# Layer 1's logarithm for two units in one instruction, with layer 2 four units behind the arguments

## The chip, the core and the metric

The kernel runs on one core of a Trainium2 chip. A core has five engines that run side by side, each through its own list of instructions in order: TensorE (PE, matrix products into PSUM), VectorE (DVE), ScalarE (ACT, functions of one argument such as Exp and Ln), GpSimd (POOL), and SyncE (SP, which issues DMAs). They wait for one another through semaphores. The metric is the device time of one execution in microseconds (us), as the median of several runs.

## The reference, cut to what matters

There are 64 graphs of 128 nodes with 64 features, and an adjacency matrix `adj` of weights in 0 to 1, mostly zeros. Two blocks follow each other, each added to its input and normalised:

```python
# block 1, for every entry d = adj[b, i, j]
e_k = exp(-10 * (d - 0.1 * k)**2)            # k = 0 .. 149
h   = softplus(e_k @ W1 + b1) - log(2)       # 64 features: "layer 1"
w_l = softplus(h @ W2 + b2) - log(2)         # 64 features: "layer 2"
x   = layernorm(x + sum_j x[i] * w_l[i, j])
# block 2: Chebyshev terms T0 .. T3 of the graph's Laplacian L
x   = layernorm(x + sum_k T_k(L) @ x @ weight[k] + bias)
```

Softplus is log(1 + exp(z)), so that each layer needs an Exp and a Ln. A sum of Ln(1 + exp(z)) over j is the Ln of a product of (1 + exp(z)); the kernel uses this for layer 2, whose Ln is taken once for each product at the end.

## The kernel before, in words

**The long stage** (about 15 to 323 us). VectorE sorts each row of `adj` so that its nonzero entries come first, and only those are put through the two layers (zeros all give one known value). The sorted entries are packed into 9 blocks of 8 *units*, 72 units, numbered q = 0 to 71. A unit is a tile of 128 x 1024 numbers and goes through these steps:

1. PE `args` (two bfloat16 products into `Z0`): the arguments of the Exp. It reads `PT`, which holds one block's entries.
2. ACT `exp_rbf` (L321): `e` = Exp(`Z0`).
3. PE `layer1` (four products of 64 x 64 weights, in float32, into `Z1`; the trace counts them as 8).
4. ACT `exp_z1` (L327): `t` = Exp(`Z1` + b1).
5. ACT `ln_z1` (L331): `h` = Ln(1 + `t`).
6. PE `layer2` (four products again, into `Z2`).
7. ACT `exp_z2` (L337): `y` = Exp(`Z2` + b2').
8. DVE multiplies 1 + `y` into the running products `PR` (L864, L866; here called product q). `y` has two buffers, so `exp_z2(q)` waits until product q-2 is done (semaphore `s_p`).

`Z0`, `Z1` and `Z2` exist once each: `layer2(q)` can't start before `exp_z2(q-1)` has read `Z2`, and `layer1(q)` not before `exp_z1(q-1)` has read `Z1`.

The order is written out by hand. ACT's loop does, for one unit q after the other, `exp_rbf(q)`, `exp_z1(q-1)`, `exp_z2(q-3)`, `ln_z1(q-1)`. PE's *step* q is `args(q+1)`, `layer1(q)`, `layer2(q-2)`. At a block's fifth step PE also transposes the next block (`transpose_block`), and at its fourth and eighth step, from the second block on, it transposes four graphs of the Laplacian (`transpose_lap`, L558, called a *lap* here, from the tiles `stage` that POOL has scaled).

DVE's *unit* q is, in this order: now and then a copy (`evac_block`, L764, copies the next block's transposed entries to `PT`, `evac_lap` takes a lap out of PSUM), in block 0 a sum of eight graphs' degrees (`deg`, L833), in block 1 a count of zeros, up to two rounds of the sort, then product q.

POOL gathers and splits the entries of coming blocks (`gather`, `split`), turns the degrees into d^-1/2 (`degree_roots`) and scales the graphs for the laps (`scale_rows`, L1032). Near the start its order is: gather and split of block 1; `degree_roots(0)`, which waits for the degrees of DVE's unit 3; gather and split of block 2; `scale_rows(0)`, which the first lap needs.

**The end of the long stage.** `logs(o)` (L370) takes the Ln of the products of eight tiles; the eight of them are spread over ACT's last units. When the last is done, the second block of the reference runs, from about 323 us to the end. It is not touched by the change.

Of the kernel before, what the change touches and what calls it, by code (L numbers as in the profile page):

```python
# [28 lines left out]
ORDER = [3, 2, 4, 5, 6, 7, 1, 0]  # L29
# [57 lines left out]
def build(nc, x, adj, W1, b1, W2, b2, WL, biasL, c_e, c_f, out):  # L87
# [5 lines left out]
    with ctx:  # L93
        def sb(name, shape, dt=f32):
            return ctx.enter_context(nc.sbuf_tensor(name, shape, dt))
# [17 lines left out]
        dd = sb("dd", [128, BI, 2])  # L113
        dl = sb("dl", [128, BI, 2])
        e = sb("e", [128, 2, UC])
        t = sb("t", [128, UC])
        h = sb("h", [128, 2, UC])
        y = sb("y", [128, 2, UC])
        junk = sb("junk", [128, UC])
        ce = sb("ce", [128, KCH * UB * 128], mybir.dt.uint16)  # L120
# [178 lines left out]
        def _(act):  # L299
# [6 lines left out]
            def setup_layer1():  # L306
                act.wait_ge(S["s_setP"], 3)
                nc.scalar.activation(t0, PM[:, 2:3], ACT.Exp, bias=b1c[:, :]).then_inc(S["s_setA"], 1)
                act.wait_ge(S["s_setA"], 2)
                nc.scalar.activation(h0, t0, ACT.Ln, bias=1.0).then_inc(S["s_setA"], 1)  # L310

            def setup_layer2():
                act.wait_ge(S["s_setP"], 4)
                act.wait_ge(S["s_setD"], 3)
                nc.scalar.activation(tq, PM[:, 3:4], ACT.Exp, bias=b2p[:, :]).then_inc(S["s_setA"], 1)
                act.wait_ge(S["s_setA"], 4)
                nc.scalar.activation(phi0, tq, ACT.Ln, bias=1.0).then_inc(S["s_setA"], 1)

            def exp_rbf(q, k):
                act.wait_ge(S["s_arg"], q + 1)  # L320
                nc.scalar.activation(e[:, k, :], Z0[:, :], ACT.Exp).then_inc(S["s_e"], 1)  # L321

            def exp_z1(q, k, first=False):
                act.wait_ge(S["s_z1"], q + 1)
                if not first:
                    act.wait_ge(S["s_h"], q)
                nc.scalar.activation(t[:, :], Z1[:, :], ACT.Exp, bias=b1c[:, :]).then_inc(S["s_t"], 1)  # L327

            def ln_z1(q, k):
                act.wait_ge(S["s_t"], q + 1)  # L330
                nc.scalar.activation(h[:, k, :], t[:, :], ACT.Ln, bias=1.0).then_inc(S["s_h"], 1)  # L331

            def exp_z2(q, k, wait=True):
                act.wait_ge(S["s_z2"], q + 1)
                if wait:
                    act.wait_ge(S["s_p"], q - 1)
                nc.scalar.activation(y[:, k, :], Z2[:, :], ACT.Exp, bias=b2p[:, :]).then_inc(S["s_y"], 1)  # L337


            for q in range(4):  # L340
                exp_rbf(q, q % 2)
                if q == 0:
                    setup_layer1()
                if q >= 1:
                    exp_z1(q - 1, (q - 1) % 2, first=q == 1)
                if q == 1:
                    setup_layer2()
                if q >= 3:
                    exp_z2(q - 3, (q - 3) % 2, wait=False)
                if q >= 1:  # L350
                    ln_z1(q - 1, (q - 1) % 2)
            exp_rbf(4, 0)
            exp_z1(3, 1)
            exp_z2(1, 1, wait=False)
            ln_z1(3, 1)
            exp_rbf(5, 1)
            exp_z1(4, 0)
            exp_z2(2, 0)
            ln_z1(4, 0)
            with act.Fori(3, UNITS // 2 - 1) as m:  # L360
                for k in range(2):
                    exp_rbf(2 * m + k, k)
                    exp_z1(2 * m + k - 1, 1 - k)
                    exp_z2(2 * m + k - 3, 1 - k)
                    ln_z1(2 * m + k - 1, 1 - k)

            def logs(o):

# [3 lines left out]
                                     ACT.Ln).then_inc(S["s_lnp"], 1)  # L372


            for k in range(2):
                q = UNITS - 2 + k
                exp_rbf(q, k)
                exp_z1(q - 1, 1 - k)
                exp_z2(q - 3, 1 - k)
                ln_z1(q - 1, 1 - k)  # L380
                logs(ORDER[k])
            exp_z1(UNITS - 1, 1)
            exp_z2(UNITS - 3, 1)
            ln_z1(UNITS - 1, 1)
            logs(ORDER[2])
            exp_z2(UNITS - 2, 0)
            logs(ORDER[3])
# [106 lines left out]
        def _(pe):  # L494
# [46 lines left out]
                quarters(Z1, w1bd[:, 0, :], e[:, u % 2, :]).then_inc(S["s_z1"], 1)  # L541

            def layer2(q, u):
                pe.wait_ge(S["s_h"], q + 1)
                pe.wait_ge(S["s_y"], q)
                quarters(Z2, w2bd[:, :], h[:, u % 2, :]).then_inc(S["s_z2"], 1)

            def transpose_block(bk, k):
                pe.wait_ge(S["s_split"], bk + 1)
# [22 lines left out]
            def block_body(bk, k, first=False, last=False, lap=True):  # L572
                for u in range(UB):
                    q = UB * bk + u
                    if lap and u in (3, 7):
                        transpose_lap(2 * (bk - 1) + (u == 7), int(u == 7))
                    if u == 4 and not last:
                        transpose_block(bk + 1, 1 - k)
                    if u < UB - 1:
                        args(q + 1, u + 1, k)  # L580
                    elif not last:
                        pe.wait_ge(S["s_pt"], bk + 2)
                        args(q + 1, 0, 1 - k)
# [12 lines left out]
            layer2(UNITS - 2, 0)
            layer2(UNITS - 1, 1)

            for n in range(5, OCTETS - 1):
                pe.wait_ge(S["s_lnp"], n)  # L600
# [111 lines left out]
        def _(dve):  # L712
# [113 lines left out]
            for bk in range(NBLK):  # L826
                for u in range(UB):
                    q = UB * bk + u
                    if u == 2 and bk + 1 < NBLK:
                        evac_block(bk + 1)  # L830
                    if bk == 0:
                        dve.wait_ge(s_adjn[u], 16)
                        V_.tensor_reduce(deg[:, 8 * u:8 * u + 8], LT[:, 8 * u:8 * u + 8, :], AX.X, ALU.add)\  # L833
                            .then_inc(S["s_deg"], 1)
                    if bk == 1:

                        after_count()
                        V_.tensor_scalar(junk[:, :], LT[:, 8 * u:8 * u + 8, :].rearrange("p b j -> p (b j)"), 0.0,  # L838
                                         0.0, ALU.is_equal, ALU.add, accum_out=okz[:, u:u + 1]).then_inc(S["s_dz"], 1)
                    if q == 3:  # L840
                        dve.wait_ge(S["s_setP"], 5)
                        V_.tensor_scalar(C1[:, :], PM[:, 64:128], 1.0 - N * LOG2, None, ALU.add)\
                            .then_inc(S["s_setD"], 1)
                    if bk >= 1 and u in (2, 6):
                        evac_lap(2 * (bk - 1) + (u == 6))
                    if q == UNITS - 8:
                        dve.wait_ge(S["s_wl"], 8 * 16)
                        V_.tensor_scalar(wl[:, 0, :], wl[:, 0, :], 2.0, None, ALU.mult).then_inc(S["s_wl2"], 1)
                    if q == UNITS - 6:
                        kept_checks()  # L850
                    for i in range(TWO_OCTETS + 2 * q, min(TWO_OCTETS + 2 * q + 2, len(SORT_ROUNDS))):
                        sort_round(i)
                    if q == UNITS - 1:
                        check_all_but_last()

                    dve.wait_ge(S["s_y"], q + 1)
                    pieces = runs_of_unit(q)
                    for n, (r, live, tile, fresh, o) in enumerate(pieces):
                        src = y[:, q % 2, 128 * r:128 * (r + live)].rearrange("p (t m) -> p t m", m=128)
                        dst = PR[:, tile:tile + live, :]  # L860
                        if runs_done:
# [302 lines left out]
```

## Time and profile before

| | us |
|---|---|
| median of 3 runs | 432.51 (432.19 to 434.5) |
| the profiled execution, own time | 434.02 |
| its span in the profile | 431.5 |
| ACT busy | 330.8 (77%) |
| PE busy | 323.9 (75%) |
| DVE busy | 293.8 (68%) |
| POOL busy | 162.9 (38%) |
| ACT between 200 and 300 us | 100.00 of 100 |
| DVE between 80 and 120 us | 37.79 of 40 |

The span is the part of the execution that the trace covers; 2.5 us of the profiled execution lie around it. A share of the whole span averages over stages with different limits, so the last two lines say more than those above them. The granted clock of PE is given as a share of full speed: 1.00 is 2.4 GHz, 0.50 is 1.2 GHz.

### The profile page before, as it was taken

What the parts mean: (1) busy time and instruction counts of PE and PEld (TensorE: products, weight loads), DVE (VectorE), ACT (ScalarE), POOL (GpSimd) and SP (SyncE); (2) the same over time, 40 slices, a digit from 0 to 9 for tenths busy, and PEclk for the clock granted to TensorE, in tenths of its full rate; (3) what the DMA queues carried; (4) which work ended last, traced back from release to release, by engine and by line L of the source; (5) the groups of instructions that cost most, each with busy time, mean ns of one, the idle gap of its engine ahead of it and who ended that gap; (6) DMA issues with size and microseconds to landing.
All of it is one profiled execution on the core that took longest, in us unless ns stands there. A gap on an engine that the chain in (4) does not pass through costs nothing.

```text
span 431.5 us, 6661 instructions
## 1 busy us (share of the span) xinstructions
PE 323.9 (75%) x2220; PEld 145.7 (34%) x2222; DVE 293.8 (68%) x717; ACT 330.8 (77%) x384; POOL 162.9 (38%) x246
## 2 busy tenths in 40 slices
PE   1878777777697787777777777776447899999893
PEld 0312121111121122121121121121104799998892
DVE  3888999999999997445554446535344677777534
ACT  1459999979899999999999999999981333333421
POOL 2030895666434436480480500602101233335220
PEclk9858999989879989999999999999666999999997
DMA  6999610000000000000000000000000001111112
GB/s 134 224 265 271 137 41 0 2 0 1 2 0 1 2 2 1 0 2 0 2 0 2 0 2 0 0 2 1 2 0 3 1 2 26 26 24 26 27 24 49
DMA packets 29116, 14.00 MB, mean 32 GB/s; under 512 B 10328, under 2 KB 28888, under 8 KB 29086
## 3 DMA queue, kind: packets, MB, share of 16 engines
q1 hardware_dynamic: 29086, 13.60, 14.4%
q8 instruction: 19, 0.31, 0.3%
q14 instruction: 11, 0.09, 0.1%
HBM read 11.50 MB, written 2.10 MB: 32 GB/s over the span
## 4 chain that ended last, share of the span: by engine, by line
DVE 30%; ACT 23%; PE 21%; issue 20%; POOL 4%; DMA 1%; SPq 0%; ACTq 0%; DVEq 0%; POOLq 0%
PE Z L496 18%; DVE PR L866 9%; ACT t L327 8%; DVE SRT L739 6%; DVE V L736 6%; ACT y L337 5%; ACT h L331 5%; ACT V L370 2%; DVE junk L838 2%; POOL y L1116 2%; PE PM L496 2%; DVE deg L833 2%; DMA V<-in_adj 1%; ACT e L321 1%; POOL stage L1100 1%
## 5 line engine op out<-in xcount | busy, mean ns | idle before, releaser
L866 DVE SCALAR_TENSOR_TENSOR PR<-y,PR 128x128 f32<-128x128 f32 (+6 forms) x120 | 98.1, 817 | 70.4 <-ACT y L337 68.5
L496 PE MATMUL Z<-e,w1bd 64*64 64x512 f32 x576 | 83.8, 650 | 32.8 <-ACT t L327 32.6
L337 ACT ACTIVATE y<-Z,b2p 128x1024 f32<-128x1024 f32 x72 | 100.1, 1391 | 10.7 <-DVEq L870 5.7
L327 ACT ACTIVATE t<-Z,b1c 128x1024 f32<-128x1024 f32 x72 | 99.8, 1387 | 0.8 <-PE Z L496 0.8
L331 ACT ACTIVATE h<-t 128x1024 f32<-128x1024 f32 x72 | 95.8, 1331 | 0.0
L321 ACT ACTIVATE e<-Z 128x1024 f32<-128x1024 f32 x72 | 92.1, 1279 | 4.2 <-PE Z L496 4.2
L496 PE MATMUL Z<-h,w2bd 64*64 64x512 f32 x576 | 84.5, 655 | 9.6 <-ACT y L337 9.6
L496 PE MATMUL Z<-PT,ce 99*128 99x512 bf16 x144 | 46.0, 403 | 31.8 <-ACT e L321 30.0
L1043 POOL TENSOR_TENSOR LT<-LT,ie 128x512 f32<-128x512 f32 x16 | 22.1, 1383 | 62.6 <-DVE LT L769 62.1
L739 DVE MAX8 SRT<-V 128x8 f32<-128x128 f32 x166 | 39.4, 283 | 7.8 <-DMA V<-in_adj 5.6
L1032 POOL TENSOR_TENSOR stage<-LT,dinv 128x512 f32<-128x512 f32 x16 | 17.2, 1080 | 68.5 <-PE PM L558 68.5
L496 PE MATMUL Z<-wl,h 128*128 128x128 f32 x196 | 38.3, 297 | 5.6 <-ACT h L412 3.6
L496 PEld LDWEIGHTS Z<-h,w2bd 64*64 64x64 f32 x576 | 18.2, 137 | 67.4 <-issue 67.3
L496 PEld LDWEIGHTS Z<-e,w1bd 64*64 64x64 f32 x576 | 17.5, 137 | 68.2 <-issue 68.2
L496 PEld LDWEIGHTS Z<-PT,ce 99*128 99x128 bf16 x144 | 8.8, 100 | 79.4 <-ACT e L321 71.3
L219 POOL COPY D<-SRT 128x16 f32<-128x16 f32 (+6 forms) x80 | 18.2, 278 | 34.9 <-DVE SRT L739 32.1
L1100 POOL TENSOR_TENSOR stage<-stage,C 128x512 f32<-128x512 f32 x7 | 8.9, 1272 | 58.6 <-ACT stage L418 58.6
L430 ACT ACTIVATE t<-e 128x512 f32<-128x512 f32 x8 | 5.0, 630 | 33.4 <-DVE e L925 33.4
L496 PEld LDWEIGHTS Z<-wl,h 128*128 128x128 f32 x196 | 27.8, 191 | 7.5 <-ACT h L412 4.7
L736 DVE MATCH_REPLACE8 V<-SRT,V 128x128 f32<-128x128 f32 x102 | 27.4, 276 | 0.0
L496 PE MATMUL Z<-blank 128*128 128x512 bf16 x40 | 14.6, 533 | 12.8 <-DVE SRT L739 9.1
L1040 POOL TENSOR_TENSOR ie<-ident,enz 128x512 f32<-128x512 f32 x16 | 19.0, 1188 | 0.7
(132 smaller groups left out, 468.3 us busy)
## 6 DMA issues: line engine op xcount, KB each, us to landing
V<-in_adj SPq DMA_DIRECT2D x16, 256.0 KB, 5.6
LT<-in_adj SPq DMA_DIRECT2D x8, 512.0 KB, 7.7
out_y<-X SPq DMA_DIRECT2D x7, 256.0 KB, 2.6
ce<-in_c_e SPq DMA_DIRECT2D x1, 396.0 KB
out_y<-X SPq DMA_DIRECT2D x2, 128.0 KB, 1.9
ce<-in_c_e SPq DMA_DIRECT2D x1, 198.0 KB
cf<-in_c_f SPq DMA_DIRECT2D x1, 128.5 KB
wl<-in_WL SPq DMA_DIRECT2D x2, 64.0 KB
```

Of the source, the lines that this page charges most:

```text
L219: last = eng.tensor_copy(D[:, at:at + live, :], SRT[:, OCT * o:OCT * o + live, 2 * lev:2 * lev + 2])
L321: nc.scalar.activation(e[:, k, :], Z0[:, :], ACT.Exp).then_inc(S["s_e"], 1)
L327: nc.scalar.activation(t[:, :], Z1[:, :], ACT.Exp, bias=b1c[:, :]).then_inc(S["s_t"], 1)
L331: nc.scalar.activation(h[:, k, :], t[:, :], ACT.Ln, bias=1.0).then_inc(S["s_h"], 1)
L337: nc.scalar.activation(y[:, k, :], Z2[:, :], ACT.Exp, bias=b2p[:, :]).then_inc(S["s_y"], 1)
L496: return nc.tensor.matmul(o, w, r, start=start, stop=stop)
L736: mr = V_.match_replace(V[:, a, :], SRT[:, a, 8 * k - 8:8 * k], V[:, a, :], 0.0)
L739: last = V_.max(SRT[:, a, 8 * k:8 * k + 8], V[:, a, :])
L866: ins = V_.scalar_tensor_tensor(dst, src, 1.0, dst, ALU.add, ALU.mult)
L1032: G.tensor_tensor(stage[:, n % 2, :, :], LT[:, 4 * n:4 * n + 4, :], dinv2[:, 4 * n:4 * n + 4].unsqueeze(2).broadcast_to([128, 4, 128]), AL ...
L1040: link(G.tensor_tensor(ie[:, :, :], ident2[:, :].unsqueeze(1).broadcast_to([128, 4, 128]), enz[:, 4 * n:4 * n + 4].unsqueeze(2).broadcast_ ...
L1043: G.tensor_tensor(LT[:, 4 * n:4 * n + 4, :], LT[:, 4 * n:4 * n + 4, :], ie[:, :, :], ALU.add)\
```

## The change

Units are taken in pairs on ACT for layer 1's Ln. `t` becomes two tiles and `h` four. `exp_z1` writes one half of the `t` pair, and `ln_pair` takes the Ln of both halves in one instruction of 2048 columns. `ln_pair` comes once for two units, so there are 36 of them and 72 fewer of the old. Layer 2 now runs four units behind the layer 1 that is issued beside it, not two. DVE's `evac_block` moves from a block's third unit to its first, and `evac_lap` from its third and seventh to its second and sixth. The arithmetic is unchanged.

```diff
@@ -113,8 +113,9 @@
         e = sb("e", [128, 2, UC])
-        t = sb("t", [128, UC])
-        h = sb("h", [128, 2, UC])
+        t2 = sb("t", [128, 2, UC])
+        h = sb("h", [128, 4, UC])
+        t = t2[:, 0, :]
...
@@ -320,15 +321,18 @@
-            def exp_z1(q, k, first=False):
+            def exp_z1(q, k, pairs):
                 act.wait_ge(S["s_z1"], q + 1)
-                if not first:
-                    act.wait_ge(S["s_h"], q)
-                nc.scalar.activation(t[:, :], Z1[:, :], ACT.Exp, bias=b1c[:, :]).then_inc(S["s_t"], 1)
-
-            def ln_z1(q, k):
-                act.wait_ge(S["s_t"], q + 1)
-                nc.scalar.activation(h[:, k, :], t[:, :], ACT.Ln, bias=1.0).then_inc(S["s_h"], 1)
+                if pairs is not None:
+                    act.wait_ge(S["s_h"], pairs)
+                nc.scalar.activation(t2[:, k, :], Z1[:, :], ACT.Exp, bias=b1c[:, :]).then_inc(S["s_t"], 1)
+
+            def ln_pair(pair, k, free=True):
+
+                act.wait_ge(S["s_t"], 2 * pair + 2)
+                if free:
+                    act.wait_ge(S["s_z2"], 2 * pair - 2)
+                nc.scalar.activation(h[:, 2 * k:2 * k + 2, :], t2[:, :, :], ACT.Ln, bias=1.0).then_inc(S["s_h"], 1)
...
@@ -337,32 +341,37 @@
-            for q in range(4):
-                exp_rbf(q, q % 2)
...
+            exp_rbf(0, 0)
+            setup_layer1()
+            exp_rbf(1, 1)
+            exp_z1(0, 0, None)
+            setup_layer2()
+            exp_rbf(2, 0)
+            exp_z1(1, 1, None)
+            ln_pair(0, 0, free=False)
+            exp_rbf(3, 1)
+            exp_z1(2, 0, 1)
             exp_rbf(4, 0)
...
+            exp_z1(3, 1, 1)
+            ln_pair(1, 1, free=False)
             exp_rbf(5, 1)
...
-            with act.Fori(3, UNITS // 2 - 1) as m:
-                for k in range(2):
-                    exp_rbf(2 * m + k, k)
-                    exp_z1(2 * m + k - 1, 1 - k)
-                    exp_z2(2 * m + k - 3, 1 - k)
-                    ln_z1(2 * m + k - 1, 1 - k)
+            exp_z1(4, 0, 2)
+            exp_z2(0, 0, wait=False)
+
+            def pair_steps(m, k, wait=True):
+                exp_rbf(2 * m, 0)
+                exp_z1(2 * m - 1, 1, m - 1)
+                exp_z2(2 * m - 5, 1, wait)
+                ln_pair(m - 1, k)
+                exp_rbf(2 * m + 1, 1)
+                exp_z1(2 * m, 0, m)
+                exp_z2(2 * m - 4, 0)
+
+            pair_steps(3, 0, wait=False)
+            pair_steps(4, 1)
+            with act.Fori(2, (UNITS // 2 - 1) // 2) as m2:
+                pair_steps(2 * m2 + 1, 0)
+                pair_steps(2 * m2 + 2, 1)
...
@@ -372,16 +381,14 @@
+            pair_steps(UNITS // 2 - 1, 0)
+            logs(ORDER[0])
+            exp_z1(UNITS - 1, 1, UNITS // 2 - 1)
+            exp_z2(UNITS - 5, 1)
+            ln_pair(UNITS // 2 - 1, 1)
+            exp_z2(UNITS - 4, 0)
+            logs(ORDER[1])
             exp_z2(UNITS - 3, 1)
-            ln_z1(UNITS - 1, 1)
             logs(ORDER[2])
             exp_z2(UNITS - 2, 0)
             logs(ORDER[3])
@@ -541,9 +548,9 @@
             def layer2(q, u):
-                pe.wait_ge(S["s_h"], q + 1)
+                pe.wait_ge(S["s_h"], q // 2 + 1)
                 pe.wait_ge(S["s_y"], q)
-                quarters(Z2, w2bd[:, :], h[:, u % 2, :]).then_inc(S["s_z2"], 1)
+                quarters(Z2, w2bd[:, :], h[:, q % 4, :]).then_inc(S["s_z2"], 1)
...
@@ -586,15 +593,15 @@
-                    if not (first and u < 2):
-                        layer2(q - 2, u)
+                    if not (first and u < 4):
+                        layer2(q - 4, u)
...
-            layer2(UNITS - 2, 0)
-            layer2(UNITS - 1, 1)
+            for q in range(UNITS - 4, UNITS):
+                layer2(q, q % UB)
...
@@ -826,7 +833,7 @@
-                    if u == 2 and bk + 1 < NBLK:
+                    if u == 0 and bk + 1 < NBLK:
                         evac_block(bk + 1)
...
@@ -841,8 +848,8 @@
-                    if bk >= 1 and u in (2, 6):
-                        evac_lap(2 * (bk - 1) + (u == 6))
+                    if bk >= 1 and u in (1, 5):
+                        evac_lap(2 * (bk - 1) + (u == 5))
```

On ACT, in a part before the loop where the steady order can be seen (`e` is `exp_rbf`, `t` is `exp_z1`, `y` is `exp_z2`, `h` is the Ln), before:

```order
L321 ACTIVATE e<-Z 128x1024
L327 ACTIVATE t<-Z,b1c 128x1024
L337 ACTIVATE y<-Z,b2p 128x1024
L331 ACTIVATE h<-t 128x1024
L321 ACTIVATE e<-Z 128x1024
L327 ACTIVATE t<-Z,b1c 128x1024
L337 ACTIVATE y<-Z,b2p 128x1024
L331 ACTIVATE h<-t 128x1024
```

and now:

```order
L328 ACTIVATE t<-Z,b1c 128x1024
L341 ACTIVATE y<-Z,b2p 128x1024
L335 ACTIVATE h<-t 128x2048
L322 ACTIVATE e<-Z 128x1024
L328 ACTIVATE t<-Z,b1c 128x1024
L341 ACTIVATE y<-Z,b2p 128x1024
L322 ACTIVATE e<-Z 128x1024
L328 ACTIVATE t<-Z,b1c 128x1024
L341 ACTIVATE y<-Z,b2p 128x1024
L335 ACTIVATE h<-t 128x2048
```

The two Ln of a pair have become one, and a `y` is no longer followed by a Ln each time: between one `t` and the next there stand either `y`, Ln of 2048 columns and `e`, or only `y` and `e`.

On PE near the start (`Z<-PT,ce` is `args`, `Z<-e,w1bd` is `layer1`, `Z<-h,w2bd` is `layer2`, `PTPf` the transposes of block 1, `diag` a product that waits for DVE), before:

```order
L496 MATMUL PM<-diag,cf 128x64
L496 MATMUL Z<-h,w2bd 64x512 x4
L496 MATMUL Z<-PT,ce 128x512 x2
L496 MATMUL Z<-e,w1bd 64x512 x4
L496 MATMUL Z<-h,w2bd 64x512 x4
L551 MATMUL PTPf<-identb,BUF 96x128 x8
L496 MATMUL Z<-PT,ce 128x512 x2
L496 MATMUL Z<-e,w1bd 64x512 x4
L496 MATMUL Z<-h,w2bd 64x512 x4
```

and now:

```order
L503 MATMUL PM<-diag,cf 128x64
L503 MATMUL Z<-PT,ce 128x512 x2
L503 MATMUL Z<-e,w1bd 64x512 x4
L558 MATMUL PTPf<-identb,BUF 96x128 x8
L503 MATMUL Z<-PT,ce 128x512 x2
L503 MATMUL Z<-e,w1bd 64x512 x4
L503 MATMUL Z<-h,w2bd 64x512 x4
L503 MATMUL Z<-PT,ce 128x512 x2
L503 MATMUL Z<-e,w1bd 64x512 x4
L503 MATMUL Z<-h,w2bd 64x512 x4
```

The first `layer2`, which came right behind the product with `diag`, now comes behind the transposes of block 1 and two steps later.

On DVE, units 0 and 1 (`deg` is a degree sum, `PT<-PTPf` is `evac_block`, MAX and MATCH_REPLACE the sort, `PR<-y` a product), before:

```order
L824 TENSOR_SCALAR diag<-cf,cols 64x64
L833 TENSOR_REDUCE deg<-LT 128x8
L739 MAX SRT<-V 128x8 x2
L736 MATCH_REPLACE V<-SRT,V 128x128 x2
L739 MAX SRT<-V 128x8 x2
L864 TENSOR_SCALAR PR<-y 128x1024
L833 TENSOR_REDUCE deg<-LT 128x8
L739 MAX SRT<-V 128x8 x2
L736 MATCH_REPLACE V<-SRT,V 128x128 x2
L739 MAX SRT<-V 128x8 x2
L866 SCALAR_TENSOR_TENSOR PR<-y,PR 128x1024
L764 COPY PT<-PTPf 96x1024
```

and now:

```order
L831 TENSOR_SCALAR diag<-cf,cols 64x64
L771 COPY PT<-PTPf 96x1024
L840 TENSOR_REDUCE deg<-LT 128x8
L746 MAX SRT<-V 128x8 x2
L743 MATCH_REPLACE V<-SRT,V 128x128 x2
L746 MAX SRT<-V 128x8 x2
L871 TENSOR_SCALAR PR<-y 128x1024
L840 TENSOR_REDUCE deg<-LT 128x8
L746 MAX SRT<-V 128x8 x2
L743 MATCH_REPLACE V<-SRT,V 128x128 x2
L746 MAX SRT<-V 128x8 x2
L873 SCALAR_TENSOR_TENSOR PR<-y,PR 128x1024
```

The copy of block 1 has moved from behind product 1 to ahead of the degree sum of unit 0.

## Rows read from the trace of the kernel before

**Rows 1.** Stages: length; PE, PEld, DVE, ACT, POOL busy; PE clock; DMA share; GB/s.

```profile
80.00:120.00 40.00, 27.96 (x178) 7.27 (x178) 37.79 (x109) 35.10 (x37) 24.54 (x37) 0.91 0.00 1
200.00:300.00 100.00, 74.91 (x511) 19.15 (x510) 51.62 (x77) 100.00 (x104) 30.92 (x37) 1.00 0.00 1
```

**Rows 2.** Timeline of ACT, steady: start, duration, engine, line, operation, tiles, shapes, count, [idle].

```profile
290.65 1.76 ACT L321 ACTIVATE e<-Z 128x1024 f32<-128x1024 f32 x1
291.60 1.83 ACT L327 ACTIVATE t<-Z,b1c 128x1024 f32<-128x1024 f32 x1
292.61 1.82 ACT L337 ACTIVATE y<-Z,b2p 128x1024 f32<-128x1024 f32 x1
293.60 1.77 ACT L331 ACTIVATE h<-t 128x1024 f32<-128x1024 f32 x1
294.55 1.74 ACT L321 ACTIVATE e<-Z 128x1024 f32<-128x1024 f32 x1
```

**Rows 3.** Timeline of ACT near the start; the first is one column wide.

```profile
20.26 0.20 ACT L317 ACTIVATE cols<-cols 128x1 f32<-128x1 f32 x1
32.05 1.05 ACT L331 ACTIVATE h<-t 128x1024 f32<-128x1024 f32 x1
```

**Rows 4.** Waits of ACT between 36 and 322 us: total, times, longest.

```profile
ACT y L337 <- DVEq L870: 5.7, 5, 2.1
```

**Rows 5.** Timeline of DVE: products 0, 1, 7, a copy, and its next wait.

```profile
32.19 0.69 DVE L864 TENSOR_SCALAR PR<-y 128x1024 f32<-128x1024 f32 x1 [1.18 <-ACT y L337]
36.36 1.23 DVE L866 SCALAR_TENSOR_TENSOR PR<-y,PR 128x1024 f32<-128x1024 f32 x1 [0.55 <-ACT y L337]
37.73 0.69 DVE L764 COPY PT<-PTPf 96x1024 bf16<-96x1024 bf16 x1
61.06 1.21 DVE L866 SCALAR_TENSOR_TENSOR PR<-y,PR 128x1024 f32<-128x1024 f32 x1
...
166.76 1.56 DVE L866 SCALAR_TENSOR_TENSOR PR<-y,PR 128x512 f32<-128x512 f32 x2 [1.19 <-ACT y L337]
```

**Rows 6.** Timeline of PE near the start and at the first lap of transposes.

```profile
28.99 1.98 PE L496 MATMUL Z<-h,w2bd 64*64 64x512 f32 x8
30.91 1.04 PE L496 MATMUL Z<-PT,ce 99*128 99x512 bf16 x2
60.71 0.66 PE L558 MATMUL PM<-cf,stage 128*128 128x128 f32 x4
```

**Rows 7.** Timeline of POOL near the start.

```profile
32.21 1.00 POOL L243 TENSOR_TENSOR BUF<-dl,BUF 128x128 bf16<-128x128 f32 x1
43.77 0.31 POOL L1051 TENSOR_SCALAR enz<-deg 128x32 f32<-128x32 f32 x1 [10.57 <-DVE deg L833]
58.50 2.04 POOL L1032 TENSOR_TENSOR stage<-LT,dinv 128x512 f32<-128x512 f32 x2
```

**Rows 8.** Timeline of PE around two falls of its clock.

```profile
92.33 1.76 PE L496 MATMUL Z<-h,w2bd 64*64 64x512 f32 x8 [1.60 <-ACT y L337]
...
151.31 1.09 PE L496 MATMUL Z<-h,w2bd 64*64 64x512 f32 x8 [0.86 <-ACT y L337]
153.08 0.60 PE L496 MATMUL Z<-PT,ce 99*128 99x512 bf16 x2 [0.68 <-ACT e L321]
154.17 1.98 PE L496 MATMUL Z<-e,w1bd 64*64 64x512 f32 x8 [0.49 <-ACT t L327]
```

**Rows 9.** Timeline of PE, end of the long stage.

```profile
293.56 1.09 PE L496 MATMUL Z<-e,w1bd 64*64 64x512 f32 x8 [0.49 <-ACT t L327]
312.44 1.98 PE L496 MATMUL Z<-h,w2bd 64*64 64x512 f32 x8 [1.68 <-ACT y L337]
```

**Rows 10.** Timeline of ACT, end of the long stage.

```profile
310.82 1.48 ACT L337 ACTIVATE y<-Z,b2p 128x1024 f32<-128x1024 f32 x1
314.48 1.11 ACT L337 ACTIVATE y<-Z,b2p 128x1024 f32<-128x1024 f32 x1 [0.31 <-PE Z L496]
315.49 7.22 ACT L370 ACTIVATE V<-PR 128x1024 f32<-128x1024 f32 x4
```

More of the change, by code:

```diff
@@ L337, in exp_z2 @@
                 nc.scalar.activation(y[:, k, :], Z2[:, :], ACT.Exp, bias=b2p[:, :]).then_inc(S["s_y"], 1)
-            for q in range(4):
-                exp_rbf(q, q % 2)
[L342 to L351, printed above, removed]
+            exp_rbf(0, 0)
[8 more added lines that the diff above has]
+            exp_z1(2, 0, 1)
             exp_rbf(4, 0)
-            exp_z1(3, 1)
-            exp_z2(1, 1, wait=False)
-            ln_z1(3, 1)
+            exp_z1(3, 1, 1)
+            ln_pair(1, 1, free=False)
             exp_rbf(5, 1)
-            exp_z1(4, 0)
-            exp_z2(2, 0)
-            ln_z1(4, 0)
-            with act.Fori(3, UNITS // 2 - 1) as m:
-                for k in range(2):
-                    exp_rbf(2 * m + k, k)
-                    exp_z1(2 * m + k - 1, 1 - k)
-                    exp_z2(2 * m + k - 3, 1 - k)
-                    ln_z1(2 * m + k - 1, 1 - k)
+            exp_z1(4, 0, 2)
[13 more added lines that the diff above has]
+                pair_steps(2 * m2 + 2, 1)
             def logs(o):
@@ L372, in logs @@
                                      ACT.Ln).then_inc(S["s_lnp"], 1)
[L375 to L382, printed above, removed]
+            pair_steps(UNITS // 2 - 1, 0)
[5 more added lines that the diff above has]
+            logs(ORDER[1])
             exp_z2(UNITS - 3, 1)
-            ln_z1(UNITS - 1, 1)
             logs(ORDER[2])
```

## The prediction

> **What bounds the kernel now.** I read the busy time by stage first, then ACT's timeline, ACT's waits, and DVE's and POOL's timelines near the start. Between 200 and 300 us ACT is busy all the time and PE at 75 of 100: there the time is the sum of ACT's instructions. Between 80 and 120 us DVE is busy 37.8 of 40 and ACT 35.1 [rows 1]: there DVE is the bound. ACT waits for DVE five times, 5.7 us in all [rows 4], for the last time at its `y` of unit 29 (at about 150 us). DVE, from product 1 at 36.36 us on, waits for no `y` again until 166.76 us [rows 5]. So there are two regimes: a chain on DVE from the first product to about unit 29, then ACT to the end of the logs.
>
> The durations of the steady stretch (1.74 to 1.83 us) overlap and aren't prices. Ends are: `e` 292.41, `t` 293.43, `y` 294.43, `h` 295.37, `e` 296.29. So `t` takes 1.02, `y` 1.00, `h` 0.94, `e` 0.92, together 3.88 us a unit [rows 2]. The ends are what other engines see: PE starts 0.13 us behind the end of `t` at 293.43 [rows 9].
>
> **The logarithm.** Of a Ln of 1024 columns (1.05 us with an idle engine ahead) 0.20 is the price of one column [rows 3], so 1024 more columns cost 0.85, and the Ln of 2048 takes 0.94 + 0.85 = 1.79 against 2 x 0.94: 0.09 saved a pair. In the DVE regime the saving only makes ACT wait more. Behind `y` of unit 29 come the Ln of units 32 to 71, 20 pairs: -1.8 us. If all 36 counted it were -3.2.
>
> **The lag of four units is neutral by itself.** `y(q)` now has two more units' `e`, `t`, `h` ahead of it, 2 x (0.92 + 1.02 + 0.94) = 5.8 us, and these are missing behind it at the end. What matters is by how much more or less than 5.8 us DVE's chain shifts.
>
> **The start of DVE's chain.** The first `layer2` began at 28.99 us, when the product with `diag` was done, and took 1.98 at the lower clock [rows 6]. Now `args` (1.04 [rows 6]) and `layer1` (1.98) come first, to 32.0; then the transposes wait for POOL's split, which ends at 33.21 [rows 7]; then `args`, `layer1` and at last `layer2(0)`. All at the lower clock: 33.2 + 1.1 (my estimate for the transposes) + 1.0 + 2.0 + 2.0 = 39.3. All at the higher (two thirds, half, half): 33.2 + 0.6 + 0.6 + 1.0 + 1.0, or 36.9 with what semaphores add. I take 38.8, since PE was busy throughout here before its clock rose and is now idle for 1.2 us. Product 0 starts 1.15 later, at 39.95 (before: 32.19). From product 0 to product 1 DVE needed 36.36 - 32.19 - 0.55 = 3.62 [rows 5], so product 1 stands at 43.6, 7.2 late, less 0.6 for the copy that stood behind it and now lies in DVE's idle time: 6.6. Against 5.8 that is about +0.9 (bounds -1.0 and +1.4). DVE's other moved copies keep their number and change nothing; their transposes are issued in time, as each stands ahead of the `layer2` that DVE's unit waits for.
>
> **A new wait: the first lap on PE.** POOL begins the roots at 43.77 us, when DVE's degrees of unit 3 are there, and the first `scale_rows` is done at 58.50 + 1.02 = 59.5, so 15.8 us behind DVE [rows 7]. The lap came at 60.71, 1.2 us later: it just didn't wait [rows 6]. It stands at step 11, which used to hold `layer2(9)` and now holds `layer2(7)`. POOL hangs on DVE's unit 3, which shifts by 6.6 us; ACT's `e(11)` hardly shifts at all. So PE stands at the lap, and behind it queue `args(12)`, `layer1(11)` and `layer2(7)`; ACT waits for `e(12)` with `t(11)` and `y(7)` behind, and DVE for product 7. Product 7 began 61.06 - 43.77 = 17.3 us behind the degrees [rows 5]. Now it needs 15.8 + lap 0.66 + `args` 0.60 + 1.09 + 1.09, less overlap 0.1, + `y` 1.11 + semaphores 0.3 = 20.5 at full clock: +3.2. At the lower clock, which an idle PE must expect, PE's part is about 5.9 and not 3.3: +5.8. POOL's work isn't touched, so nothing excuses less than 3.2. I take the middle, +4.5. ACT's lead can't repay it: it is idle too. Later laps have slack, since the next gather waited for the sort anyway.
>
> **The clock of PE in the ACT regime.** Count from the end of a `t`. Normal order now is `y`, `e`, next `t`: that `t` must start 1.00 + 0.92 + 1.02 - 1.11 = 1.83 later. Its `layer1` starts after 0.13, takes 1.09 and is seen after 0.06: 1.28, in time by 0.55. The following `y`, likewise, in time by 0.55: its `layer2` starts when the earlier `y` ends. At 1.98 each, as [rows 8] shows for 1.2 GHz, `layer1` is 0.3 late and `layer2` then 1.3 late. Before, the Ln and `e` stood between and covered 1.98. And PE now idles in a lump: `layer2` ends 0.13 + 1.09 = 1.2 behind the one `y`, the next `args` waits for Ln and `e`, 1.79 + 0.92 + 0.13 = 2.8: a gap of 1.6 us, followed by 0.60 of work and a gap of 0.4. What did the clock do in such places? After one gap of 1.60 it fell in the `layer2` that followed (1.76 us, part slow). After gaps of 0.86, 0.68 and 0.49 around 1.09 and 0.60 of work it fell too (1.98) [rows 8]. With 0.68 and 0.49 alone it stayed at 1.00 for 100 us [rows 1]. In half of the 20 pairs a lap fills the long gap with 0.66. Of the other 10 I let 5 fall. A fall hits both products only in part, costing 0.4 to 1.1 us; I take 0.65. +3.3 us, bounds 0 and 20 x 0.65 = 13. In the DVE regime ACT's waits take most of it.
>
> The Trainium skill, "TensorE: Matmul & The Clock Gate", section "A second HAM failure mode: psum-queue depth-cycling", tells of micro-idles between groups of products that make the clock swing between its two levels and cost throughput. By that rule falls would come in most pairs, toward the 13 us; the fall behind gaps of 0.86, 0.68 and 0.49 agrees with it, and the steady stretch before the change, with shorter gaps, does not show it.
>
> **The drain.** Now `y(68)` to `y(71)` each come behind one long instruction (Ln 1.79, or a log of 7.22 / 4 = 1.8). From one `y`'s end to the next, PE at the lower clock needs 0.14 + 1.98 + 0.06 + 1.11 = 3.3, and ACT itself 1.8 + 1.0 = 2.8. Exactly this is seen once before: ends at 312.30 and 315.59, 3.29 apart [rows 9, 10]. Four times 0.5 is +2.0, less the 0.5 of today, of which that one is part: +1.5. At full clock 2.4 is needed, and it were -0.5.
>
> **Sum.** -1.8 + 0.9 + 4.5 + 3.3 + 1.5 = +8.4 us on the profiled execution's 434.0 (span 431.5 and 2.5 around it), so 442.4. That execution is 1.5 above the median, so the median goes from 432.5 to 440.9.
>
> **Rivals.**
> - *The clock seldom falls* (at most one or two in the regime of ACT, 0.7 us): -1.8 + 0.9 + 4.5 + 0.7 + 1.5 = +5.8: 438.3. For it: 100 us without a fall. Against it: [rows 8].
> - *The clock stays up in all places*, so that start and drain are cheap too: -1.8 - 1.0 + 3.2 + 0 - 0.5 = -0.1: 432.4. Against it: the drain and the start ran at 1.2 GHz before.
> - *Faster: ACT's greater lead swallows PE's stand at the first lap, and the clock stays up.* The place is `y(7)`: if DVE lags there so far that product 7 isn't waiting, the price of 3.2 is gone: -3.3, 429.2. It decides if DVE comes to product 7 more than 20.5 us behind its degrees of unit 3. Against it: units 4 to 6 don't change on DVE.
> - *Falls in every pair, laps or not*: 13 in place of 3.3: +18.1: 450.6. For it: once slow, PE needs about 2 x (1.04 + 3.9) = 9.9 us for a pair that ACT does in 2 x 3.88 - 0.09 = 7.7.
>
> **How the numbers follow.** Forecast 0.42 (own range 438 to 444), few falls 0.24, clock up 0.12, faster 0.10, every pair 0.12. Half a per cent, 2.2 us, is about what a measurement of this kernel tells from no change: faster is below 430.3, slower above 434.7. Faster: 0.10 and a third of clock up, 0.13. Same: the rest of clock up and a part of few falls where the lap costs little, 0.18. Slower: 0.69. The range goes from the middle of the cases near no change, 431.5, into the last rival, 449.
>
> **What would show it.** The Ln of 2048 about 0.85 longer than one of 1024 with nothing ahead; product 0 near 40 us; a wait of PE at the first lap near 59 to 66 us with DVE idle before product 7; between 200 and 300 us stretches at 0.50 and ACT's `y` waiting for PE by 0.3 to 1 us; in the drain four waits for PE. I am wrong in the main if PE's first lap doesn't wait, or if the granted clock stays at 1.00 through the gaps of 1.6 us.

## The result, and the profile after

| | before | after |
|---|---|---|
| median, us | 432.88 (4 runs) | 443.43 (441.49 to 443.64, 4 runs) |
| profiled execution, own time | 434.02 | 441.49 |
| its span | 431.5 | 439.0 |
| mean granted clock of PE | 0.932 | 0.901 |

The ratio is 1.0225, with a 95% interval of 1.019 to 1.0261: slower, by about 2%. (One more run beside the first three gives before's 432.88, against 432.51 in the prediction.) The two profiled executions differ by 7.5 us and the medians by 10.6: before's profiled execution was 1.1 above its median, after's was the fastest of its four, by 1.9. Traces can explain the 7.5; the other 3 us lie in executions that I have no trace of.

By stage, in the columns of [rows 1], the changed kernel:

```profile
80.00:120.00 40.00, 30.18 (x196) 8.29 (x188) 37.65 (x106) 37.88 (x35) 24.33 (x38) 0.91 0.00 1
200.00:300.00 100.00, 75.67 (x503) 19.30 (x495) 51.72 (x74) 98.04 (x90) 28.39 (x36) 0.95 0.00 1
```

Between 200 and 300 us ACT is no longer busy all the time (98.0 of 100), and PE's clock averages 0.95 where it was 1.00. ACT's steady timeline, to set beside [rows 2]:

```profile
278.51 1.95 ACT L335 ACTIVATE h<-t 128x2048 f32<-128x2048 f32 x1
280.31 1.06 ACT L322 ACTIVATE e<-Z 128x1024 f32<-128x1024 f32 x1
281.21 1.17 ACT L328 ACTIVATE t<-Z,b1c 128x1024 f32<-128x1024 f32 x1
282.21 1.17 ACT L341 ACTIVATE y<-Z,b2p 128x1024 f32<-128x1024 f32 x1
283.21 1.09 ACT L322 ACTIVATE e<-Z 128x1024 f32<-128x1024 f32 x1
```

The Ln of 2048 columns starts 1.80 us (278.51 to 280.31) ahead of what follows it. What ACT waited for from 36 us to the end of the logs (total, times, longest):

```profile
ACT y L341 <- PE Z L503: 6.7, 13, 0.7
ACT e L322 <- PE Z L503: 5.5, 2, 5.2
ACT t L328 <- PE Z L503: 2.4, 5, 0.7
ACT y L341 <- DVEq L877: 0.3, 1, 0.3
```

Before, there stood 5.7 us of waits for DVE [rows 4]. Now DVE's part is 0.3, and ACT waits for PE 20 times, in all three of its inputs: `y`, `e`, `t`. DVE is still the bound ahead of unit 29: between 80 and 120 us it is busy 37.65 of 40, and behind product 7 its timeline shows no wait for a `y` until 180.84 us. ACT's waits there have moved to PE, which itself waits for DVE's `evac_lap` at five laps between 97 and 163 us, 0.9 to 2.7 us each; before, no lap of that stretch waited. The first of the five:

```profile
97.89 0.63 PE L565 MATMUL PM<-cf,stage 128*128 128x128 f32 x4 [1.69 <-DVE LT L776]
```

The `y` of unit 29 and of unit 71, the last, in the changed kernel:

```profile
158.69 1.15 ACT L341 ACTIVATE y<-Z,b2p 128x1024 f32<-128x1024 f32 x1
321.69 1.11 ACT L341 ACTIVATE y<-Z,b2p 128x1024 f32<-128x1024 f32 x1 [0.31 <-PE Z L503]
```

and that of unit 29 before (the last one stands in [rows 10]):

```profile
150.05 1.11 ACT L337 ACTIVATE y<-Z,b2p 128x1024 f32<-128x1024 f32 x1 [0.83 <-DVEq L870]
```

**The first lap.** DVE in the changed kernel, products 0, 1 and 7:

```profile
39.28 0.69 DVE L871 TENSOR_SCALAR PR<-y 128x1024 f32<-128x1024 f32 x1 [2.27 <-ACT y L341]
42.83 1.21 DVE L873 SCALAR_TENSOR_TENSOR PR<-y,PR 128x1024 f32<-128x1024 f32 x1
71.27 1.23 DVE L873 SCALAR_TENSOR_TENSOR PR<-y,PR 128x1024 f32<-128x1024 f32 x1 [3.91 <-ACT y L341]
```

POOL, the end of the split of block 1, the start of the degree roots and the two `scale_rows`:

```profile
31.99 0.46 POOL L244 TENSOR_TENSOR BUF<-dl,BUF 128x128 bf16<-128x128 f32 x1
49.70 0.31 POOL L1058 TENSOR_SCALAR enz<-deg 128x32 f32<-128x32 f32 x1 [17.24 <-DVE deg L840]
63.30 3.02 POOL L1039 TENSOR_TENSOR stage<-LT,dinv 128x512 f32<-128x512 f32 x2
```

PE, the transposes of block 1, the first lap and the `layer1` behind it:

```profile
32.51 1.09 PE L558 MATMUL PTPf<-identb,BUF 128*96 128x128 bf16 x8 [0.76 <-POOL BUF L244]
65.37 1.12 PE L565 MATMUL PM<-cf,stage 128*128 128x128 f32 x4 [6.67 <-POOL stage L1039]
67.27 1.76 PE L503 MATMUL Z<-e,w1bd 64*64 64x512 f32 x8
```

POOL begins at 49.70 (before 43.77 [rows 7]), since it hangs on DVE's unit 3. PE stands 6.67 us at the first lap. DVE, which had no wait at all there, waits 3.91 us for the `y` of product 7, which starts at 71.27 and not at 61.06 [rows 5]. The lap took 1.12 us, where it took 0.66 before: the clock had fallen while PE stood.

**Falls of the clock.** PE in the changed kernel, at one of the five falls between unit 29 and unit 65:

```profile
170.25 0.61 PE L503 MATMUL Z<-PT,ce 99*128 99x512 bf16 x2 [1.53 <-ACT e L322]
171.35 1.99 PE L503 MATMUL Z<-e,w1bd 64*64 64x512 f32 x8 [0.49 <-ACT t L328]
173.07 1.76 PE L503 MATMUL Z<-h,w2bd 64*64 64x512 f32 x8
```

the stage at this fall, with the granted clock as the third number from the end:

```profile
171.10:174.40 3.30, 3.05 (x16) 0.84 (x16) 3.09 (x6) 3.03 (x4) 3.14 (x8) 0.50 0.00 0
```

and ACT there:

```profile
173.39 1.11 ACT L328 ACTIVATE t<-Z,b1c 128x1024 f32<-128x1024 f32 x1 [0.27 <-PE Z L503]
174.97 1.11 ACT L341 ACTIVATE y<-Z,b2p 128x1024 f32<-128x1024 f32 x1 [0.47 <-PE Z L503]
```

Behind a gap of 1.53 us come 0.61 of work and a gap of 0.49, and then `layer1` and `layer2` take 1.99 and 1.76 us. Both of ACT's instructions that need them are late, by 0.27 and 0.47.

**The drain.** PE in the changed kernel, two of the last `layer2`:

```profile
313.05 1.99 PE L503 MATMUL Z<-h,w2bd 64*64 64x512 f32 x8 [1.54 <-ACT y L341]
316.35 1.98 PE L503 MATMUL Z<-h,w2bd 64*64 64x512 f32 x8 [1.32 <-ACT y L341]
```

and the `y` that wait for them:

```profile
315.09 1.11 ACT L341 ACTIVATE y<-Z,b2p 128x1024 f32<-128x1024 f32 x1 [0.30 <-PE Z L503]
318.39 1.11 ACT L341 ACTIVATE y<-Z,b2p 128x1024 f32<-128x1024 f32 x1 [0.29 <-PE Z L503]
```

The `y` end at 316.20 and 319.50, 3.30 apart, what was seen once before the change [rows 9] [rows 10]. Three `y`, those of units 69 to 71, wait like this; that of unit 68 doesn't.

### The profile page after: what moved, and what is told of

Same layout as the page of the kernel before. It is cut to its first block, busy times and chain, and to the rows that moved or that the text cites. A ratio compares the mean times of both kernels' runs of the same rounds, so it can differ in the third digit from the quotient of the medians.

```text
span 439.0 us, 6665 instructions
## 1 busy us (share of the span) xinstructions
PE 328.3 (75%) x2222; PEld 149.4 (34%) x2222; DVE 296.4 (68%) x717; ACT 329.7 (75%) x348; POOL 158.1 (36%) x246
## 4 chain that ended last, share of the span: by engine, by line
ACT 27%; issue 23%; DVE 23%; PE 15%; POOL 8%; DMA 1%; ACTq 1%; SPq 0%; DVEq 0%; POOLq 0%
PE Z L503 12%; ACT h L335 9%; ACT t L328 7%; ACT y L341 6%; DVE PR L873 6%; DVE SRT L746 4%; DVE V L743 4%; POOL y L1123 2%; DVE junk L845 2%; ACT V L379 2%; PE PM L503 2%; ACT e L322 1%; POOL dinv L1061 1%; DMA V<-in_adj 1%; POOL stage L1107 1%
## 5 line engine op out<-in xcount | busy, mean ns | idle before, releaser
L873 DVE SCALAR_TENSOR_TENSOR PR<-y,PR 128x128 f32<-128x128 f32 (+6 forms) x120 | 100.0, 833 | 66.7 <-ACT y L341 64.2
L503 PE MATMUL Z<-e,w1bd 64*64 64x512 f32 x576 | 88.1, 682 | 19.8 <-ACT t L328 19.8
L503 PE MATMUL Z<-h,w2bd 64*64 64x512 f32 x576 | 89.2, 687 | 7.2 <-ACT y L341 7.2
L341 ACT ACTIVATE y<-Z,b2p 128x1024 f32<-128x1024 f32 x72 | 84.4, 1173 | 7.0 <-PE Z L503 6.7
L328 ACT ACTIVATE t<-Z,b1c 128x1024 f32<-128x1024 f32 x72 | 84.1, 1168 | 4.7 <-PE Z L503 4.7
L322 ACT ACTIVATE e<-Z 128x1024 f32<-128x1024 f32 x72 | 77.4, 1075 | 12.5 <-PE Z L503 12.5
L335 ACT ACTIVATE h<-t 128x2048 f32<-128x2048 f32 x36 | 70.6, 1960 | 0.1
L503 PEld LDWEIGHTS Z<-h,w2bd 64*64 64x64 f32 x576 | 21.0, 145 | 63.8 <-issue 62.7
L220 POOL COPY D<-SRT 128x16 f32<-128x16 f32 (+6 forms) x80 | 16.1, 253 | 47.7 <-DVE SRT L746 47.6
L565 PE MATMUL PM<-cf,stage 128*128 128x128 f32 x64 | 10.8, 293 | 15.4 <-DVE LT L776 8.7
```

The costliest lines, as they stand in the source:

```text
L220: last = eng.tensor_copy(D[:, at:at + live, :], SRT[:, OCT * o:OCT * o + live, 2 * lev:2 * lev + 2])
L328: nc.scalar.activation(t2[:, k, :], Z1[:, :], ACT.Exp, bias=b1c[:, :]).then_inc(S["s_t"], 1)
L335: nc.scalar.activation(h[:, 2 * k:2 * k + 2, :], t2[:, :, :], ACT.Ln, bias=1.0).then_inc(S["s_h"], 1)
L503: return nc.tensor.matmul(o, w, r, start=start, stop=stop)
```

## The experiments

All medians below are to be set beside 443.4 for the changed kernel; before, in the same sessions, had 432.9 to 433.3. The changed kernel itself was measured in the first session alone, so that differences of a few tenths say nothing.

**The first lap two steps later** (PE):

```diff
-                    if lap and u in (3, 7):
+                    if lap and u in (5 if bk == 1 else 3, 7):
```

> The changed kernel with one lap moved: the first lap of transposes stands two steps later on PE (step 13 in place of 11). If PE's stand at the first lap holds up the chain on DVE, PE no longer stands 6.7 us there, DVE's wait ahead of product 7 (3.9 us) goes, and the whole is 2.5 to 4 us faster than the changed kernel (443.4), about 440. Rival, the stand is covered by ACT's lead and the lost time lies elsewhere: the wait goes and the time stays within 1 us of 443.4.

Measured: 437.4 us (436.2 to 440.6, 4 runs), ratio to before 1.0113 (1.0063 to 1.0164): 6.0 less than the changed kernel. PE's timeline:

```profile
60.50 1.99 PE L503 MATMUL Z<-e,w1bd 64*64 64x512 f32 x8 [0.49 <-ACT t L328]
66.90 0.66 PE L565 MATMUL PM<-cf,stage 128*128 128x128 f32 x4
```

and DVE's, product 7:

```profile
66.43 1.21 DVE L873 SCALAR_TENSOR_TENSOR PR<-y,PR 128x1024 f32<-128x1024 f32 x1
```

The lap comes at 66.90 and doesn't wait; product 7 starts at 66.43 with no idle time ahead, 4.8 us earlier, of which 0.8 is an earlier first `y`. So the stand was no covered wait: the rival falls. The gain is larger than I expected. In the traces the last `y` comes 3.7 us earlier and the span is 4.7 shorter; the rest of the 6.0 lies in executions without a trace, whose four times here spread over 4.3 us. `layer1` at 60.50 ran slow here too: the fall of the clock isn't a matter of the stand alone.

**Layer 2 twice in two units of eight**, which fills the long gap of the pairs without a lap:

```diff
+                if twice:
+                    quarters(Z2, w2bd[:, :], h[:, q % 4, :])
                 quarters(Z2, w2bd[:, :], h[:, q % 4, :]).then_inc(S["s_z2"], 1)
...
-                        layer2(q - 4, u)
+                        layer2(q - 4, u, twice=u in (0, 4))
```

> The changed kernel in which PE computes layer 2 twice, with the same result, in the first and fifth unit of each block, so that the long gap of 1.6 us in the pairs without a lap is filled. If the gaps let PE's clock fall and the falls hold up ACT, the falls between 160 and 310 us (five of 3.4 us) are gone or nearly so, and with them ACT's waits for PE there (3.3 us): 3 to 5 us faster than the changed kernel. Rival, ACT's waits come from the order and not from the clock: same number of waits, same time or more, since PE has 1.1 us more work in two units of eight.

Measured: 439.1 us (437.8 to 441.2, 4 runs), ratio 1.0141 (1.0099 to 1.0184): 4.3 less. The stage from 160 to 300 us, first with layer 2 twice:

```profile
160.00:300.00 140.00, 112.41 (x808) 30.68 (x800) 82.25 (x134) 140.00 (x129) 54.79 (x92) 1.00 0.00 1
```

then the changed kernel:

```profile
160.00:300.00 140.00, 107.15 (x711) 28.25 (x708) 78.69 (x132) 136.75 (x125) 51.71 (x90) 0.94 0.00 1
```

PE has more work (112.4 against 107.2 busy), its clock stays at 1.00, and ACT is busy in all 140 us; it waits for PE not once in this stage. The gain lies within what I expected. From the end of `y` of unit 29 to that of unit 65 it takes 137.7 us, 141.8 in the changed kernel and 139.4 in the kernel before. So ACT's waits came from the clock; the order alone, at full clock, costs ACT nothing, and the 18 pairs of this stretch gain 1.7 us.

**Two Ln of 1024 in place of one of 2048**, all else as changed:

```diff
-                nc.scalar.activation(h[:, 2 * k:2 * k + 2, :], t2[:, :, :], ACT.Ln, bias=1.0).then_inc(S["s_h"], 1)
+                nc.scalar.activation(h[:, 2 * k, :], t2[:, 0, :], ACT.Ln, bias=1.0)
+                nc.scalar.activation(h[:, 2 * k + 1, :], t2[:, 1, :], ACT.Ln, bias=1.0).then_inc(S["s_h"], 1)
```

> The changed kernel with each Ln of 2048 columns taken as two of 1024 in the same place; everything else, the lag too, as in the change. If the merged Ln saves 0.09 us a pair behind unit 29: 1.8 us slower than the changed kernel, at most 3.2. Rival, the merged Ln saves the whole price of a column, 0.2 us a pair: 4 us slower and more. Rival, it saves nothing: same time.

Measured: 446.5 us (446.2 to 446.6, 4 runs), ratio 1.0303 (1.0279 to 1.0327): 3.1 more. ACT with two Ln:

```profile
48.82 1.13 ACT L335 ACTIVATE h<-t 128x1024 f32<-128x1024 f32 x1
49.77 1.13 ACT L336 ACTIVATE h<-t 128x1024 f32<-128x1024 f32 x1
50.72 1.10 ACT L322 ACTIVATE e<-Z 128x1024 f32<-128x1024 f32 x1
```

and in the changed kernel at the same place:

```profile
49.65 1.98 ACT L335 ACTIVATE h<-t 128x2048 f32<-128x2048 f32 x1
51.45 1.09 ACT L322 ACTIVATE e<-Z 128x1024 f32<-128x1024 f32 x1
```

Two take 1.90 us to the next start, one takes 1.80: 0.10 a pair, so 2.0 for the 20 pairs behind unit 29 and 3.6 for all 36. The medians differ by 3.1, at my upper bound and not at 1.8. The traces show where: against the changed kernel, `y(7)` ends 0.2 us later, `y(26)` 0.4, `y(29)` 1.6 and `y(71)` 4.0. So between `y(7)` and `y(26)`, where DVE is the bound, the merged Ln saves next to nothing, as predicted. 1.2 us came with `y(27)`, in a fall of the clock behind a lap, where the changed kernel's trace has no fall; 2.4 came behind unit 29. A saving of 0.2 a pair is excluded by the starts, and no saving at all by the time.

The stage from 160 to 300 us with two Ln:

```profile
160.00:300.00 140.00, 107.33 (x698) 28.64 (x696) 77.39 (x132) 136.44 (x141) 51.24 (x90) 0.93 0.00 1
```

The clock falls here as it does with one Ln (0.93 and 0.94). So not the merged instruction but the order in pairs, with the lag of four that stands with it, opens the gap. No run has the lag without the pairs, so these two aren't told apart.

**PE kept busy in the drain**:

```diff
+            pe.wait_ge(S["s_e"], UNITS)
             for q in range(UNITS - 4, UNITS):
+                for _ in range(6):
+                    mm(Z0[:, 0:512], blank[:, 0:128], blank[:, :])
                 layer2(q, q % UB)
```

> The changed kernel with six products of zeros (bfloat16, 512 columns) ahead of each of the last four layer 2, into a tile that is no longer needed, so that PE stays busy in the drain. If the drain is dear because PE has fallen to 1.2 GHz, the last three layer 2 take 1.09 and not 1.98 us and the y follow each other by 2.8 and not 3.3 us: 1.5 us faster than the changed kernel. Rival, the drain is bound by ACT and the clock there costs nothing: no change in the distance of the y.

Measured: 442.3 us (441.5 to 442.6, 4 runs), ratio 1.02 (1.0175 to 1.0225): 1.2 less. PE's last two `layer2`:

```profile
317.79 1.09 PE L503 MATMUL Z<-h,w2bd 64*64 64x512 f32 x8 [0.30 <-ACT y L341]
320.56 1.09 PE L503 MATMUL Z<-h,w2bd 64*64 64x512 f32 x8 [0.28 <-ACT y L341]
```

and the last two `y`:

```profile
319.26 1.15 ACT L341 ACTIVATE y<-Z,b2p 128x1024 f32<-128x1024 f32 x1
322.03 1.16 ACT L341 ACTIVATE y<-Z,b2p 128x1024 f32<-128x1024 f32 x1
```

One of the groups of zeros:

```profile
318.81 1.47 PE L503 MATMUL Z<-blank 128*128 128x512 bf16 x6
```

`layer2` takes 1.09, and the `y` follow each other by 2.77. From the end of `y(67)` to that of `y(71)` it takes 11.2 us and not 12.7: 1.5 less, as expected, of which the medians show 1.2. The clock was the cause.

**The start in another order**: the product with `diag` behind `layer2(0)`, the transposes of block 1 and DVE's copy of them one unit later.

```diff
-                    if u == 4 and not last:
+                    if u == (5 if first else 4) and not last:
...
-                    if first and u == 2:
-                        setup_counts()
...
+                    if first and u == 4:
+                        setup_counts()
...
-                    if u == 0 and bk + 1 < NBLK:
+                    if u == (0 if bk else 1) and bk + 1 < NBLK:
                         evac_block(bk + 1)
```

> The changed kernel with PE's order near the start altered: the product with diag, which waits for DVE until 28.2 us, comes behind layer 2 of unit 0 and not two steps ahead of it, the transposes of block 1 one step later, and DVE's copy of block 1 ahead of product 1. If the start of DVE's chain counts, y of unit 0 ends near 35 in place of 39.2 us, all that follows moves by the same 4 us, and the kernel is 3 to 4.5 us faster than the changed one, about 439.5. Rival, the chain on DVE is held by the sort or by POOL, not by y of unit 0: product 7 stays near 71 us, and the time within 1 us of 443.4.

Measured: 440.1 us (438.9 to 441.9, 4 runs), ratio 1.0145 (1.0118 to 1.0171): 3.3 less. But its trace doesn't show all of it. DVE, products 0 and 7:

```profile
36.65 0.69 DVE L871 TENSOR_SCALAR PR<-y 128x1024 f32<-128x1024 f32 x1 [5.55 <-ACT y L341]
70.13 1.22 DVE L873 SCALAR_TENSOR_TENSOR PR<-y,PR 128x1024 f32<-128x1024 f32 x1 [4.91 <-ACT y L341]
```

Product 0 starts 2.6 us earlier (at 36.65; I had expected the `y` before it to end near 35), product 7 only 1.1 earlier, behind a wait of 4.9 us: the stand at the first lap took back a part. The span of this execution (439.3) is no shorter than the changed kernel's (439.0). Taken by itself this run doesn't settle the term; the runs below do.

**All four together, the same with two Ln, and the same without the new start.** The fourth, "all but the start", is the first without the diff just shown. In these three, layer 2 isn't computed twice in block 0.

> The changed kernel with all four mendings: first lap two steps later, layer 2 computed twice in the first and fifth unit of blocks 1 to 8, PE kept busy in the drain, and the start as in e5_start. If the terms are the ones named and add up (6.0 + 4.3 + 1.2 measured, 4 forecast for the start), about 428, that is 1% faster than the kernel before. If the first lap and the start are one and the same loss on DVE's chain, only about 431 to 432, the same as before.

> e6_all with each Ln of 2048 columns taken as two of 1024. If the merged Ln is worth what it was in the changed kernel, 2 to 3 us slower than e6_all. If DVE is now the bound for longer, under 1 us slower: then what is gained against the kernel before comes from the start and the lag, and not from the merged Ln.

> e6_all with PE's order near the start and DVE's first copy as in the changed kernel. If the start of DVE's chain counts by itself, 3 to 4 us slower than e6_all (429.9): about 433.5. If the start and the first lap are one loss, within 1 us of e6_all.

| kernel | median, us | ratio to before, 95% interval |
|---|---|---|
| all four | 429.9 (428.3 to 430.9, 6 runs) | 0.9916 (0.9891 to 0.9941) |
| all four, two Ln of 1024 | 432.2 (430.1 to 433.6, 12 runs) | 0.9968 (0.9952 to 0.9984) |
| all but the start | 433.0 (431.7 to 434.3, 12 runs) | 0.9993 (0.998 to 1.0006) |

The stage from 160 to 300 us and DVE's product 0, with all four:

```profile
160.00:300.00 140.00, 110.55 (x788) 30.08 (x790) 79.17 (x115) 140.00 (x128) 51.17 (x82) 1.00 0.00 1
```

```profile
33.71 0.69 DVE L876 TENSOR_SCALAR PR<-y 128x1024 f32<-128x1024 f32 x1 [2.23 <-ACT y L341]
```

The last `y` with all four, then without the new start:

```profile
309.18 1.47 ACT L341 ACTIVATE y<-Z,b2p 128x1024 f32<-128x1024 f32 x1
```

```profile
312.85 1.43 ACT L341 ACTIVATE y<-Z,b2p 128x1024 f32<-128x1024 f32 x1
```

All four came to 429.9: 1.9 above the 428 of full addition and 1.1 below the lower edge for one common loss, so this run alone doesn't tell them apart. Without the new start the kernel is 3.1 us slower, as expected for a loss of its own, and it is so over the whole length: `y(7)` ends at 65.7 and 62.1, `y(71)` at 314.3 and 310.7, 3.6 apart at both places. So the start counts by itself once the first lap doesn't wait. The merged Ln is worth 2.3 us here, at the lower end of what I expected. In these two traces 1.4 us of the difference stand at `y(7)`, 1.3 at `y(29)` and 2.9 at `y(71)`: some of it comes from the start, none between, and the rest behind unit 29. Lap, layer 2 and drain together give 443.4 - 433.0 = 10.4, where one by one they gave 6.0 + 4.3 + 1.2 = 11.5: they add up but for 1.1; with the start it is 13.5 and 14.8. "All four" is 3.3 us faster than before (433.2 in its session). With two Ln in place of one it is still 1.1 faster, the interval just under 1; without the new start it can't be told from before.

## Why the prediction was right or wrong, point by point

The forecast was +8.4 us between the profiled executions; they differ by 7.5. The last `y` ends 7.2 us later (322.80 and 315.59). For the median the forecast was 440.9, and 443.4 was measured: within the range, which was wide enough to hold two of the rivals as well, and 2.5 short. The step from one execution to the median failed: I took the profiled execution to lie 1.5 above the median, as the one before the change did, and it lay 1.9 below. Step by step:

- *The logarithm, -1.8.* Right in size for a pair: 0.09 forecast, 0.10 seen in the starts. That the saving is lost where DVE is the bound is borne out by the two pairs of traces with one and two Ln.
- *The lag is neutral.* The `y` of unit 29 ends 8.7 us later (159.84 and 151.17) and the last one 7.2; had the 5.8 us not been given back, it would be far more.
- *The start of DVE's chain, +0.9.* Mis-sized. Product 0 stood at 39.28 (forecast 39.95), product 1 at 42.83 (forecast 43.6), 6.5 later than before. Less the copy's 0.6 and the neutral 5.8 that is +0.1. The clock wasn't the reason: all products up to `layer2(0)` (1.93 us) ran at 1.2 GHz, and PE was fast only from 38.0 on. The transposes began at 32.51 and not at 33.2, since POOL's last instruction of the split took 0.46 us and not 1.00 as in [rows 7].
- *The first lap, +4.5.* Product 6 was 5.9 us late, product 7 10.2 late: 4.3. What queued behind the lap was what the working named, and the lower clock in it too. The experiment that moves the lap settles it. That "later laps have slack" was wrong: five of them waited for DVE's `evac_lap`. No run moves these, so what they cost isn't shown; at product 27 nothing of it was left to see.
- *What was lost at product 7 stays lost until unit 29.* This step was wrong by 1.5 us. Product 27 began 10.0 us later but ended only 8.6 later. Its two instructions took 2.87 us in the trace of before and 1.40 in that of after. First DVE before, then POOL beside it, last DVE in the changed kernel:

```profile
147.09 2.87 DVE L866 SCALAR_TENSOR_TENSOR PR<-y,PR 128x512 f32<-128x512 f32 x2
```

```profile
148.04 1.37 POOL L1040 TENSOR_TENSOR ie<-ident,enz 128x512 f32<-128x512 f32 x1
```

```profile
157.13 1.40 DVE L873 SCALAR_TENSOR_TENSOR PR<-y,PR 128x512 f32<-128x512 f32 x2
```

Before, POOL worked beside this product; after, it stood idle. In the ten traces 42 products of 1024 columns, in one or two instructions, took more than 1.6 us, and beside each of them POOL ran one of its own products for the laps (L1032, L1040 and L1043 before); of the products with POOL idle none did, and 23 others took their usual time beside such work. No run moves POOL's work, so it isn't shown to be the cause, but it is unlikely to be chance. The prediction carried over a meeting of the two that the new order no longer has at this place.

- *Falls of the clock, +3.3, five of them at 0.65.* Five came between unit 29 and unit 65. Their price was 0.8 each: this stretch grew by 2.4 us (141.8 against 139.4), and 18 pairs saved 1.6, so 4.0 for five; with the gap filled the stretch was 4.1 shorter. That it was the clock, the filled gap shows. That five of the nine long gaps would do it I couldn't know; it was a guess between 0 and 10.
- *The drain, +1.5.* From `y(65)` to `y(71)` the time went from 25.0 to 21.2 us: -3.8, against -5.8 that the lag gives back, so +2.0, with what two pairs save already in it. The clock's part was three waits of 0.5, not the four of the forecast. Part of it is that `y` of odd units now come early in their pair, `y(65)` among them. The distance of 3.3 us at 1.2 GHz was as forecast.

Together: 0.1 + 4.3 - 1.5 - 1.6 + 4.0 + 2.0 = 7.3, and 7.2 was measured at the last `y`. This agreement checks nothing, since the last two terms are what the measured distances leave over; the runs with the gap and the drain filled are what bears them out. The misses have both signs, and that they cancel in part is luck: the total was nearer than the terms.

The Trainium skill, "TensorE: Matmul & The Clock Gate", section "A second HAM failure mode: psum-queue depth-cycling", tells of short idle times between groups of products, frequent enough that the clock swings between its two levels. The trace agrees: the clock fell behind gaps of 1.53 us. My reading of it as falls in most pairs went too far: five of 18 pairs fell between unit 29 and unit 65.

## What to carry to other kernels

A merged instruction saved its 0.1 us each time, and yet the kernel lost about 10 us, since the pairing and the lag that it needs changed the order on the other engines. PE's short gaps became one long one, and its clock fell (4.3 us given back by filling it); the first `layer2` came later (3.1 us), and the first lap came at the wrong place (6.0 us). When an order is lagged, look at each step of the in-order queues for what now stands beside it: here a lap that had 1.2 us to spare came to stand ahead of the work for product 7, and one line that moved it gave 6 us back. Where a needed lag opens a gap on PE, repeating a product into the same tile was cheaper than the fall it prevented.

## What the runs showed of the hardware

- ACT's completion falls behind its starts in a long stretch without a wait: durations read 1.74 to 1.83 us near 290 us in the kernel before [rows 2] and 1.06 to 1.17 for the same instructions in the changed one near 280 us, behind a wait that ended at 269.90 us. The distance between ends, not the duration, is the price.
- A gap of 1.53 us on PE, with a second one of 0.49 us soon behind it, did not always let the clock fall: between 160 and 300 us of the changed kernel there were five falls at nine such gaps, and none in this stage with the gap filled, in layer 2 twice and in all four (granted clock 1.00).
- At its product DVE took 2.87 us in place of 1.40 while POOL ran `TENSOR_TENSOR` on 128 x 512 tiles beside it.
- At 1.2 GHz `layer1` and `layer2` took 1.98 us against 1.09, and the six products of zeros ahead of each `layer2` (1.47 us) kept them at 1.09 through the drain.
